# Layer-0 bias in the last row of W1, chain steps in new slots, and by-query scores in 256-column products

## The diff under test

- The last row of W1 (and of Wg) is replaced by the bias, the last element of a normalised layer-0 token by 1. As the token sums to zero, the old last row is subtracted from the other 127 instead: one fp32r product of 40 rows selects it for each expert, and the fp32 mean products go.
- Each by-query score product of 512 columns is made as two of 256.
- Jobs of kinds 0 and 3 normalise on VectorE in one step, without the shift step and ScalarE.
- All tables of slots, and the starts of the jobs, are new; slots now begin at -400. The low parts of W2 are made in two operations in place of one.

The tables of TensorE (kinds 0 to 2) and of the DMA queue, and the core of the rest:

```diff
@@ -47,58 +47,57 @@
     FFN += [(HIDDEN, _e + 1, c) for c in range(HC)] if _e + 1 < E else []
     FFN += [(OUT, _e, c) for c in range(HC)]
 POSITIONS = len(FFN)
-B1_ROWS = 32 + E
+LAST_ROWS = 32 + E
 
 FIRST_FFN = 64
-TURN_GATED = (-8, -4, 4, 14, 19, 28, 35, 44)
-FORM_GATED = (-4, 0, 3, 4, 13, 20, 23, 33)
-HIGH_GATED = (-10, -8, 9, 13, 15, 28, 35, 46)
-LOW_GATED = (-9, -1, 8, 14, 22, 28, 32, 46)
...
-PE_AT = (dict(count=-7, turn0=-3, query=-2, by_query=(18, 18, 18, 20), turn_max=26, by_key=(30, 30, 35, 36), values=38,
-              project=45, turn1=50, logits=55, turn_gates=57),
-         dict(count=-1, turn0=2, query=5, by_query=(15, 16, 19, 19), turn_max=22, by_key=(28, 29, 30, 30), values=37,
-              project=44, turn1=56, logits=57, turn_gates=62),
-         dict(turn0=3, query=5, by_query=(9, 12, 15, 16), turn_max=20, by_key=(25, 27, 27, 29), values=31, project=37,
-              turn1=49, mix_rk=54, mix_v=57),
-         dict(turn0=9, query=35, by_query=(40, 51, 53, 62), turn_max=63, by_key=(73, 76, 81, 91), values=92,
-              project=101, turn1=106, mix_rk=114, mix_v=125))
...
-SP_AT = (dict(stack_keys=-2, stack_mask=-2, stack_queries=1, stack_max=18),
-         dict(stack_keys=-38, stack_mask=1, stack_queries=8, stack_max=12),
-         dict(stack_keys=-6, stack_mask=7, stack_queries=13, stack_max=19, store=70),
-         dict(stack_keys=4, stack_mask=4, stack_queries=11, stack_max=65, store=113))
...
-PE_PREP = dict(keys0=-16, values0=-1, means=2, fold=(6, 6, 6, 6, 11, 12, 19, 24), keys1=75, values1=82)
...
-JOB_TABLE = [(0, 0, 0, -1, 0), (0, 1, 1, 10, 0), (0, 2, 0, 76, 1), (1, 0, 1, 133, 2), (0, 3, 0, 140, 1),
-             (1, 1, 1, 197, 2), (0, 4, 0, 204, 1), (1, 2, 1, 261, 2), (0, 5, 0, 268, 1), (1, 3, 1, 325, 2),
-             (0, 6, 0, 332, 1), (1, 4, 1, 389, 2), (0, 7, 0, 396, 1), (1, 5, 1, 453, 2), (1, 6, 0, 517, 2),
-             (1, 7, 1, 595, 3)]
...
+PE_AT = (dict(count=-168, turn0=-120, query=-104, by_query=(-78, -69, -62, -59), turn_max=-51, by_key=(-31, -30, -18,
+              -14), values=-7, project=13, turn1=41, logits=45, turn_gates=58),
+         dict(count=3, turn0=8, query=14, by_query=(21, 21, 23, 25), turn_max=28, by_key=(35, 36, 38, 39), values=41,
+              project=48, turn1=58, logits=62, turn_gates=65),
+         dict(turn0=2, query=5, by_query=(10, 10, 12, 13), turn_max=16, by_key=(24, 24, 26, 27), values=31,
+              project=39, turn1=51, mix_rk=58, mix_v=61),
...
+SP_AT = (dict(stack_keys=-113, stack_mask=-79, stack_queries=-53, stack_max=-17),
+         dict(stack_keys=-34, stack_mask=3, stack_queries=22, stack_max=22),
+         dict(stack_keys=-17, stack_mask=-13, stack_queries=8, stack_max=20, store=64),
+         dict(stack_keys=-157, stack_mask=4, stack_queries=-84, stack_max=-83, store=-9))
...
+PE_PREP = dict(keys0=-237, values0=-195, means=-168, fold=(-141, -141, -101, -99, -85, -53, -35, -21), keys1=101,
...
+JOB_TABLE = [(0, 0, 0, -5, 0), (0, 1, 1, 35, 0), (0, 2, 0, 74, 1), (1, 0, 1, 137, 2), (0, 3, 0, 138, 1), (1, 1, 1,
+             201, 2), (0, 4, 0, 202, 1), (1, 2, 1, 265, 2), (0, 5, 0, 266, 1), (1, 3, 1, 329, 2), (0, 6, 0, 330, 1),
+             (1, 4, 1, 393, 2), (0, 7, 0, 394, 1), (1, 5, 1, 457, 2), (1, 6, 0, 521, 2), (1, 7, 1, 769, 3)]
...
+        self.alone = kind in (0, 3)
+        self.shifted = sum(not j.alone for j in same)
...
+FIRST_SLOT = -400
...
-        def gate_mean():
-
-            pe.wait_ge(s_const, 1)
-            nc.tensor.matmul(hp[1][:, 0:E], mean_w[:, :], wg[:, :], start=True, stop=True).then_inc(s_wgp, 1)
-
-        def first_bias(e):
-
-            if e % 2 == 0:
-                pe.wait_ge(s_ld[f"w1_{e // 2}"], 16)
+        def last_row(e):
+
             if e == 0:
                 pe.wait_ge(s_sel, 1)
-                pe.wait_ge(s_b1, 3)
+                pe.wait_ge(s_last, 2)
                 pe.wait_ge(s_mf2, 1)
-                pe.wait_ge(s_wg, 2)
+                pe.wait_ge(s_vf, 2)
+                pe.wait_ge(s_bo, 1)
             wait_past(pe, s_folded, e - 3)
-            nc.tensor.matmul(fold_banks[e % 4], mean_w[:, :], w1_raw[e // 2][:, e % 2, :], start=True, stop=False)
-            nc.tensor.matmul(fold_banks[e % 4], sel[0:B1_ROWS, e, :], b1, start=False, stop=True).then_inc(s_fold_ps, 1)
+            nc.tensor.matmul(fold_banks[e % 4], sel[0:LAST_ROWS, e, :], last, start=True, stop=True).then_inc(s_fold_ps, 1)
...
-            nc.tensor.matmul(c.scores[u % 2], c.Q[:, g, P * h:P * (h + 1)], c.KB[:, g, :],
-                             start=True, stop=True).then_inc(c.s_qm, 1)
+            for o in range(2):
+                mm = nc.tensor.matmul(c.scores[u % 2][:, T * o:T * (o + 1)], c.Q[:, g, P * h:P * (h + 1)],
+                                      c.KB[:, g, T * o:T * (o + 1)], start=True, stop=True)
+            mm.then_inc(c.s_qm, 1)
...
         def normalise(j, i, dst):
             c = sets[j.set]
-            act.wait_ge(c.s_shift, 2 * j.n + i + 1)
+            act.wait_ge(c.s_shift, 2 * j.shifted + i + 1)
             if i and j.layer == 0:
                 wait_past(act, s_xw, E * (j.b - 1))
+            width = P - 1 if i and j.layer == 0 else P
             for h in range(TH):
-                o = nc.scalar.activation(dst[:, h, :], x[:, j.b, h, :], ACT.Identity, bias=c.shift[:, h:h + 1],
+                o = nc.scalar.activation(dst[:, h, 0:width], x[:, j.b, h, 0:width], ACT.Identity, bias=c.shift[:, h:h + 1],
                                          scale=c.rstd[:, h:h + 1])
             o.then_inc(c.s_tok, 1)
 
...
-            dve.wait_ge(s_wgp, 1)
-            nc.vector.tensor_tensor(wg_all[:, :], wg_all[:, :], hp[1][:, 0:E], ALU.subtract).then_inc(s_wg, 1)
-
-        def fold_first_bias(e):
-            raw = w1_raw[e // 2][:, e % 2, :]
+            nc.vector.tensor_tensor(wg[0:P - 1, :], wg[0:P - 1, :], wg_last[0:P - 1, :], ALU.subtract).then_inc(s_wg, 1)
+
+        def fold_last_row(e):
+            raw = w1_raw[e // 2][0:P - 1, e % 2, :]
+            if e % 2 == 0:
+                dve.wait_ge(s_ld[f"w1_{e // 2}"], 16)
             dve.wait_ge(s_fold_ps, e + 1)
-            nc.vector.tensor_tensor(raw, raw, fold_banks[e % 4], ALU.subtract).then_inc(s_folded, 1)
-
-        def bias_rows():
+            nc.vector.tensor_tensor(raw, raw, fold_banks[e % 4][0:P - 1, :], ALU.subtract).then_inc(s_folded, 1)
+
...
             dve.wait_ge(c.s_rstd, 2 * j.n + i + 1)
-            o = nc.vector.scalar_tensor_tensor(c.shift[:, :], c.mv[:, :, 0], -1.0, c.rstd[:, :], ALU.mult, ALU.mult)
-            if i == 1 and j.layer == 0:
-                o.then_inc(s_t1, 1)
-                dve.wait_ge(s_t1, j.b + 1)
-                o = nc.vector.tensor_scalar(c.shift[:, :], c.shift[:, :], 1.0, None, ALU.add)
-            o.then_inc(c.s_shift, 1)
+            wait_past(dve, c.s_tok, 2 * j.n + i)
+            nc.vector.scalar_tensor_tensor(c.shift[:, :], c.mv[:, :, 0], -1.0, c.rstd[:, :], ALU.mult, ALU.mult).then_inc(c.s_shift, 1)
+
+        def normalise(j, i, dst):
+
+            c = sets[j.set]
+            dve.wait_ge(c.s_rstd, 2 * j.n + i + 1)
+            width = P - 1 if i and j.layer == 0 else P
+            for h in range(TH):
+                o = nc.vector.tensor_scalar(dst[:, h, 0:width], x[:, j.b, h, 0:width], c.mv[:, h, 0:1], c.rstd[:, h:h + 1],
+                                            ALU.subtract, ALU.mult)
+            o.then_inc(c.s_tok, 1)
 
...
             if p == t["shift0"]:
-                shift(j, 0)
+                if j.alone:
+                    normalise(j, 0, sets[j.set].tok)
+                else:
+                    shift(j, 0)
...
-        "w1": c(np.asarray(inputs["L0_ffn_W1"]).transpose(1, 0, 2)),
+        "w1": c(np.concatenate([np.asarray(inputs["L0_ffn_W1"]).transpose(1, 0, 2)[0:D - 1],
+                                np.asarray(inputs["L0_ffn_b1"]).reshape(1, E, HID)], 0)),
```

More of the change, by code:

```diff
@@ L92 @@
-PE_PREP = dict(keys0=-16, values0=-1, means=2, fold=(6, 6, 6, 6, 11, 12, 19, 24), keys1=75, values1=82)
[L93 to L97, removed]
-JOB_TABLE = [(0, 0, 0, -1, 0), (0, 1, 1, 10, 0), (0, 2, 0, 76, 1), (1, 0, 1, 133, 2), (0, 3, 0, 140, 1),
-             (1, 1, 1, 197, 2), (0, 4, 0, 204, 1), (1, 2, 1, 261, 2), (0, 5, 0, 268, 1), (1, 3, 1, 325, 2),
-             (0, 6, 0, 332, 1), (1, 4, 1, 389, 2), (0, 7, 0, 396, 1), (1, 5, 1, 453, 2), (1, 6, 0, 517, 2),
-             (1, 7, 1, 595, 3)]
+TURN_GATED = (-14, -8, 3, 11, 20, 26, 33, 43)
@@ new lines @@
+FORM_GATED = (-8, -3, 8, 21, 37, 44, 49, 51)
+HIGH_GATED = (-13, -2, 5, 11, 21, 28, 32, 40)
+LOW_GATED = (-14, 0, 5, 8, 20, 25, 36, 44)
+PE_EXPERTS = 67
+ACT_EXPERTS = 64
+DVE_EXPERTS = 66
+PE_AT = (dict(count=-168, turn0=-120, query=-104, by_query=(-78, -69, -62, -59), turn_max=-51, by_key=(-31, -30, -18,
[4 more added lines that the diff above has]
+              project=39, turn1=51, mix_rk=58, mix_v=61),
+         dict(turn0=-168, query=-165, by_query=(-151, -144, -130, -89), turn_max=-82, by_key=(-79, -73, -71, -68),
```

(123 more changed lines are left out.)

4 lines of the change are left out of this document (1 added, 3 removed).

## The computation

```python
x = x + xattn0(layernorm(x), ctx, ctx, ...)      # 16 heads of 8, 64 keys, two masks
x = x + ffn0(layernorm(x), Wg, bg, W1, b1, W2, b2)
x = x + xattn1(layernorm(x), ctx, ctx, ...)
x = x + ffn1(layernorm(x), W_r, W_k, W_v, mu_r, mu_k)

def ffn0(x, Wg, bg, W1, b1, W2, b2):             # 8 experts, D = 128, H = 512
    probs = sigmoid(x @ Wg + bg)
    weights = probs * (probs > 0.5)
    h = relu(einsum('td,edh->eth', x, W1) + b1[:, None, :])
    expert_out = einsum('eth,ehd->etd', h, W2) + b2[:, None, :]
    return einsum('te,etd->td', weights, expert_out)
```

## Where the time went without the edit

| | us |
|---|---|
| median of 3 runs | 468.82 (468.28 to 470.36) |
| the profiled execution | 466.68 |
| its span in the trace | 464.7 |
| PE busy | 382.8 (82%) |
| DVE busy | 304.2 (65%) |
| ACT busy | 207.3 (45%) |
| POOL busy | 140.4 (30%) |
| mean granted TensorE clock | 0.903 |

### Its profile

How to read it: one execution, slowest core, us unless ns; L and a number is a source line. 1 busy time by engine, 2 the same in 40 slices (tenths; PEclk the granted TensorE clock), 3 DMA queues, 4 the chain that set the end, 5 groups by cost and what they waited for, 6 DMA issues and landing times.

```text
span 464.7 us, 7646 instructions
## 1 busy us (share of the span) xinstructions
PE 382.8 (82%) x2795; PEld 314.2 (68%) x2795; DVE 304.2 (65%) x675; ACT 207.3 (45%) x461; POOL 140.4 (30%) x192
## 2 busy tenths in 40 slices
PE   0769875979896999799979997999799999998453
PEld 0523243877786888688868876888688988888132
DVE  1660746695795779568966896779668856756322
ACT  1110462635463556354645464556354645554212
POOL 0120764551271126112621162126112412410300
PEclk9965576899998999899989999999899999999665
DMA  8967111030344003500250026002500200400200
GB/s 277 326 141 150 36 50 51 13 80 10 99 92 50 10 23 64 63 10 22 56 71 8 25 47 81 11 21 60 67 13 13 34 12 13 92 1 12 44 1 11
DMA packets 31175, 26.27 MB, mean 57 GB/s; under 512 B 11442, under 2 KB 28794, under 8 KB 31138
## 3 DMA queue, kind: packets, MB, share of 16 engines
q1 hardware_dynamic: 29346, 21.99, 23.4%
q10 hardware_dynamic: 1792, 3.80, 2.4%
HBM read 9.00 MB, written 2.10 MB: 24 GB/s over the span
## 4 chain that ended last, share of the span: by engine, by line
PE 53%; DVE 14%; DMA 7%; issue 6%; ACT 3%; POOL 1%; SPq 1%; POOLq 0%; DVEq 0%
PE expert_out L682 6%; DMA second_q_stack<-second_negmax_T 6%; PE expert_out L683 5%; PE expert_out L684 5%; PE hidden L668 5%; PE hidden L669 4%; PE hidden L670 4%; PE gated_T L658 2%; DVE first_shift L966 2%; DVE reluL L1026 2%; PE first_misc L541 2%; DVE second_negmax L992 1%; PE first_scores L546 1%; PE second_misc L541 1%; PE second_scores L530 1%
## 5 line engine op out<-in xcount | busy, mean ns | idle before, releaser
L1026 DVE SCALAR_TENSOR_TENSOR reluL<-hidden,reluH 128x512 fp32r<-128x512 f32 x128 | 86.2, 684 | 16.6 <-ACT reluH L801 16.4
L801 ACT ACTIVATE reluH<-hidden 128x512 fp32r<-128x512 f32 x128 | 76.2, 597 | 41.7 <-PE hidden L670 40.6
L668 PE MATMUL hidden<-gated_H,w1H 128*128 128x256 f32 x256 | 80.6, 315 | 7.7 <-DVE reluL L1026 6.6
L682 PE MATMUL expert_out<-reluH,w2H 128*128 128x256 f32 x256 | 82.2, 321 | 0.1
L683 PE MATMUL expert_out<-reluL,w2H 128*128 128x256 f32 x256 | 73.2, 286 | 0.0
L684 PE MATMUL expert_out<-reluH,w2L 128*128 128x256 f32 x256 | 73.0, 285 | 0.0
L669 PE MATMUL hidden<-gated_L,w1H 128*128 128x256 f32 x256 | 72.7, 284 | 0.0
L670 PE MATMUL hidden<-gated_H,w1L 128*128 128x256 f32 x256 | 72.4, 283 | 0.0
L1207 POOL TENSOR_TENSOR gated_tok<-xn,gate_w 128x256 f32<-128x256 f32 x64 | 40.5, 642 | 64.1 <-PE gated_T L658 59.7
L668 PEld LDWEIGHTS hidden<-gated_H,w1H 128*128 128x128 f32 x256 | 49.0, 191 | 15.1 <-issue 11.7
L682 PEld LDWEIGHTS expert_out<-reluH,w2H 128*128 128x128 f32 x256 | 49.7, 194 | 7.2 <-issue 4.8
(11 more groups left out here) (225 smaller groups left out, 745.7 us busy)
## 6 DMA issues: line engine op xcount, KB each, us to landing
first_q_stack<-mask_rows SPq DMA_DIRECT2D x8, 512.0 KB, 5.4
first_q_stack<-first_q_split SPq DMA_DIRECT2D x24, 128.0 KB, 5.6
second_q_stack<-second_q_split SPq DMA_DIRECT2D x24, 128.0 KB, 5.6
first_exp<-w_dram ACTq DMA_DIRECT2D x2, 512.0 KB, 7.7
w_stage<-w_dram ACTq DMA_DIRECT2D x2, 512.0 KB, 10.3
second_exp<-w_dram ACTq DMA_DIRECT2D x2, 512.0 KB, 13.4
first_q_mask<-mask_rows SPq DMA_DIRECT2D x16, 64.0 KB, 2.0
second_q_stack<-mask_rows SPq DMA_DIRECT2D x2, 512.0 KB, 4.6
```

The lines of the kernel that those rows point to most:

```text
L668: nc.tensor.matmul(o, w1H[:, e, cols], xH[:, e % 2, :], start=True, stop=False)
L682: nc.tensor.matmul(y_ps, w2H[:, e, cols], rH[e % 2][:, c, :], start=False, stop=False)
L801: nc.scalar.activation(rH[e % 2][:, c:c + 2, :].rearrange("p c t -> p (c t)"), hp[c // 2][:, :], ACT.Relu).then_inc(s_rH, 1)
L1026: nc.vector.scalar_tensor_tensor(rL[e % 2][:, c:c + 2, :].rearrange("p c t -> p (c t)"), hp[c // 2][:, :], 0.0, rH[e % 2][:, c:c + 2, :].r ...
```

## On the chip

Change in run time: -11.3%.

| | before | after |
|---|---|---|
| median, us | 468.55 (4 runs, 464.36 to 470.36) | 415.08 (4 runs, 414.35 to 415.86) |
| span of the profiled execution, us | 464.7 | 413.2 |
| ratio | | 0.887 (95% interval 0.8809 to 0.8932) |

The account below looks back on a forecast made before the run. TensorE, taking instructions in program order, was held to set the end through idle or slow stretches at the start and in each steady period. 468.8 - 11 (start) - 17 (steady) + 1.5 (split products) = 442 us, range 430 to 455.

Parts of the forecast that it names:

- The stall and its cause: Steady periods: by-key scores wait six times for the maxima's transfer, issued behind the other chain's queries; 16.5 us in all.
- the steady term: Steady periods of two chains: 12 us of waits and 5 us of clock removed by the new order, 17 us.
- The clock: Behind the wait in steady periods TensorE's granted clock falls to 0.50: 1 us or more lost each time, 5 us counted.
- The start: Before the first expert product at 81 us: fewer fold products, earlier turn, VectorE normalising; at most 17 us, 11 counted.
- The columns: By-query products split in two: 64 more products and weight loads of 0.19 us, mostly overlapped; 1 to 2 us back.
- The tail: After the last expert product: the chain stays as it was; under 1 us.
- The strongest way to the other side: Batch 0 to 1: TensorE waits for chain 1, started 25 slots later; stalls move; about 472 us; slower given 0.05.

Follow-up runs that it names:

- code alone: All of the change but the slot tables and job starts, which are those of the kernel before; 452.34 us, ratio 0.9696 to the kernel before.

## Looking back

### Why the prediction pointed the right way and fell short by half

The measured outcome is 415.1 us, 53 us or 11.3% faster, where 442 us (430 to 455) was forecast. The kernel takes 16 chains, one for each batch and layer, through the engines between the expert products, and a steady period is one layer-0 and one layer-1 chain beside the experts of one batch. The main cause is that TensorE no longer runs dry in the steady periods. In the stretch from the first expert output to the last it was without work for 32.7 us of 341.3 before the change and for 3.5 us of 299.6 after it, and its granted clock there, 0.98 before, is 1.00. The largest part that one edit could be given is the order of one transfer: with the row maxima of the layer-1 chain issued ahead of the other chain's stacked queries, by two entries of the DMA queue's table, the kernel before took 447.1 us, 19.5 us less; with that order alone put back, the changed kernel took 442.3 us, 27 us more, of which some 3 us lie in the start and are there without this edit as well. A part as large, 19 us, comes from the new slots of the engines' own steps and the starts of the jobs.

- **The stall and its cause: right.** The prediction named the wait of the scores by key for the row maxima, the order of the two issues in the DMA queue, the distance between turn and use, and the clock behind the wait. In the kernel before the maxima landed 5.2 us after their issue; issued first, they were there within 2.5 us in the kernel before and 3.1 us in the changed one. The Trainium skill says on the page "DMA: Bandwidth & Descriptors", section "Two DMAs through the same engine are not ordered", that within one queue of one DMA engine descriptors start in order. The traces agree: the small transfer of the maxima took 5.2 us behind the three transfers of the queries and at most 2.5 us ahead of them.
- **The size of the steady term: wrong, and this is the step that failed.** It put 12 us of waits and 5 us of clock, 17 us; the expert stretch became 41.7 us shorter. It added up one row of the waits, cut that by a quarter, and put the rest of the period at nothing. For what it counted the size was near: the order of the transfers alone gave 19.5 us. But a period of 47.0 us had 42.0 us of busy TensorE, so 5.0 us were idle, of which that row was 3.0; the others, waits of up to 1.2 us that VectorE ended (the low parts of the relu output and the masked query), were never counted, nor the first period (41.6 us with 37.0 busy) nor the last ones. The new slots removed nearly all of it: with the new code and the turned transfers but the old slots (434.1 us) waits of those two kinds were 5.8 and 4.1 us in 90 to 380 us, and in the changed kernel (415.1 us) 1.3 and 0.6 us in 112.9 to 350 us. The slots of the engines' steps and the starts of the jobs are worth the 19 us between these two. The waits named explain less than half of them; busy time fell too, from 302.3 to 296.1 us over the expert stretch at a clock of 1.00 in both, and why is open.
- **The clock: right in kind, and in size near.** A fall of the clock behind the wait was forecast to cost 1 us or more each time, 5 us in all. A clock of 0.96 over a period of 47 us is 1.9 us lost, by estimate, and the one steady period of the kernel before that kept 1.00, with the same wait of 3.0 us, was 1.6 us shorter than the two ahead of it, with waits of 3.0 and 3.1 us (45.5 against 47.0 and 47.1); 0.98 over the expert stretch is about 7 us. In the changed kernel with the old order of the transfers the clock stood at 0.50, the 1.2 GHz level, for some 6 us behind one wait of 3.2 us. The Trainium skill describes this on the page "TensorE: Matmul & The Clock Gate", section "HAM oscillation — how this bites in real kernels": a wait for a transfer in every round of a loop lets the clock fall in every round. The traces agree in four of the five steady periods of the kernel before, where waits of 2.9 to 3.5 us stand, and not in the fifth. With the wait filled by expert products (scores by key 3 to 5 slots later, transfers as before) the clock stayed at 1.00 in four of five steady periods and the kernel took 454.6 us in place of 467.4.
- **The start: right in its causes, and in size with some luck.** 11 us were forecast for the fold of the bias into W1 without its fp32 mean products, the earlier turn of the maxima and the normalising on VectorE; the first expert output came 10.9 us earlier. The first scores came 6.4 us earlier, and the turn followed the last maximum by 0.1 in place of 5.0 us. But two runs of nearly the same kernel, one with only the transfers' order put back and one with only the 512 columns, had their first expert output at 79.1 and 78.8 us in place of 76.1, only 8 us earlier than before. With all of the change but the slot tables it came 8.7 us earlier, so the code can account for all that is sure of it. One part of the sum did not come: the shift of 2.3 us went, but the normalising on VectorE that took its place lasted 2.51 us, beside two GpSimd operations of 2.50 us together.
- **The columns: forecast as 1 to 2 us back, measured as nothing.** With products of 512 columns the changed kernel had the same periods, 39.9 and 40.3 us. It took 417.5 us, but its 2.4 us more lie ahead of the experts, and 1.7 us of them were there before the first product whose width changed: two VectorE steps on the masks took 1.2 us each beside GpSimd operations, in place of 0.3 us.
- **The tail: forecast under 1 us less, measured 1.1 us more** (37.4 us against 36.3).
- **The strongest way to the other side** (chain 1, started later, competes with the first experts, and the stalls move to other steps; about 472 us) did not happen: the first period became 4.9 us shorter, of which the code alone gave 3.3.

The parts together: code alone 14.3 us, transfers' order alone 19.5 us, both 33.4 us (they add, within a few us), slots of the engines' steps and job starts the remaining 19 us. Within those 19 us no single step was tried. Between the profiled spans of these two runs lie 17.8 us: 10.9 in five steady periods, 2.5 in the next, 1.6 in the first, 1.7 in the start, which is within its variation, and 1.1 from the last batch on.

### What to carry to other kernels

Where one engine is to be kept busy by interleaved chains, take what a new order can give from the windows: span less busy time over the whole stretch, plus the share that the clock lost, and not from the one wait that leads the list. Here that sum was 32.7 + 7 us, and the stretch became 41.7 us shorter. It is an estimate and no upper limit, since busy time can fall a little too. In a DMA queue that serves two chains, put the small transfer that an engine will wait for ahead of the bulky ones of the other chain, and check in the trace that its issue does not stand behind an issue that waits for something else (here that held back maxima that were ready by 2.9 us). Where it can't be moved, move its use behind other work, which here gave two thirds as much. And before 2 or 3 us are given to an edit, see in the trace that they lie behind the first instruction that the edit changed.

### What the runs showed of the hardware that was not expected

- In the first 25 us of the kernel before the granted clock in the trace is 1.00, but an fp32 product pair of 128x256 took 1.22 us at 18.2 us, as it did at 39.7 us with a clock of 0.50, and 0.59 us in the steady part at 182.8 us. A clock of 1.00 ahead of the first dense stretch did not mean full speed here.
- The clock can fall without a wait of 3 us: in the kernel before with its scores by key later, it stood at 0.50 from 126 to 132 us, soon after TensorE had waited for 1.2 us at 123 us. And it can stay: one wait of 3.0 us in the kernel before was followed by no fall.
- Some VectorE operations took two to four times as long beside GpSimd operations. In the kernel after, normalising two blocks took 2.51 us at 63.8 us beside GpSimd's 2.50 us, 1.33 us at 378.5 us beside 2.25 us of GpSimd, and 0.60 us at 402.9 us with GpSimd idle. The step that makes mask_now took 0.34 us there, and 1.19 us in the run with 512 columns, where two GpSimd operations of 2.15 us together had begun 1.1 us before it.
